# Masks at another point of TensorE's order, counts split by part, a wait of the row loads moved, late scatters without pacing

**Profiler page.** The page is one execution under the profiler, slowest core; times in us unless marked ns, Lnnn a source line. Parts: engine busy times, 40 slices in busy tenths (PEclk is TensorE's granted clock), DMA queues, the critical chain, the costliest instruction groups (busy, mean ns, idle before and its releaser), DMA issues.

```text
span 3203.0 us, 63127 instructions
## 1 busy us (share of the span) xinstructions
PE 2639.2 (82%) x20446; PEld 1933.0 (60%) x20446; DVE 2388.3 (75%) x4644; ACT 1867.7 (58%) x6123; POOL 2112.2 (66%) x1876
## 2 busy tenths in 40 slices
PE   4446666888888888872571799999999999999998
PEld 2224443555555555541340688888888887888888
DVE  7999989999999999872880455555555556888887
ACT  0334447888888888871460455555555555666663
POOL 6688878878877878777777688888888881000000
PEclk8556767999999999996675899999999999999999
DMA  3656564556555555566998999999999997777761
GB/s 98 190 170 184 171 185 130 176 172 183 169 173 182 170 175 182 169 186 199 283 285 244 335 361 359 360 360 362 369 358 359 359 362 236 222 222 222 223 196 42
DMA packets 551829, 751.11 MB, mean 235 GB/s; under 512 B 192202, under 2 KB 427806, under 8 KB 551498
## 3 DMA queue, kind: packets, MB, share of 16 engines
q1 hardware_dynamic: 422458, 439.00, 45.5%
q0 software_dynamic: 96160, 291.60, 24.5%
q10 hardware_dynamic: 32880, 16.39, 1.7%
HBM read 500.16 MB, written 246.06 MB: 233 GB/s over the span
## 4 chain that ended last, share of the span: by engine, by line
PE 48%; POOL 25%; issue 10%; DVE 8%; DMA 5%; ACT 2%; SPq 1%; POOLq 0%; DVEq 0%; ACTq 0%
POOL table_s L615 24%; PE bank L1622 13%; PE bank L1649 12%; PE bank L1631 7%; PE bank L1640 6%; PE bank L1616 3%; DVE parts L849 3%; DMA ring<-sources 3%; PE bank L1997 1%; DMA table_s<-ring,place 1%; PE bank L987 1%; PE bank L940 1%; DVE row_base L790 1%; PE bank L1989 1%; PE bank L1045 1%
## 5 line engine op out<-in xcount | busy, mean ns | idle before, releaser
L615 POOL DMA_INDIRECT table_s<-ring,place x1612 | 1886.6, 1170 | 507.5 <-issue 457.7
L694 ACT ACTIVATE row_base<-row_base 128x196 f32<-128x196 f32 x1414 | 495.8, 355 | 156.4 <-DVE row_base L786 156.4
L1725 DVE TENSOR_REDUCE gmax<-bank 128x1 f32<-128x384 f32 (+1 forms) x400 | 301.4, 754 | 280.9 <-PE bank L1622 271.5
L1684 ACT COPY exT<-bank 128x384 f32<-128x384 f32 x596 | 268.0, 483 | 404.6 <-PE bank L1640 402.8
L1622 PE MATMUL bank<-kT,G 128*128 128x512 f32 (+2 forms) x1192 | 473.5, 506 | 0.3 <-ACT kT L1677 0.3
L1649 PE MATMUL bank<-kv_rows,exT 128*128 128x129 f32 x3576 | 465.9, 275 | 0.1
L1649 PEld LDWEIGHTS bank<-kv_rows,exT 128*128 128x128 f32 x3576 | 431.5, 192 | 0.5 <-issue 0.5
L733 ACT CAST work<-bank 128x392 bf16<-128x392 f32 x784 | 353.7, 501 | 131.6 <-PE bank L1026 119.8
L1045 PE MATMUL bank<-parts,work 128*128 128x384 bf16 x2401 | 425.8, 328 | 0.0
L1677 ACT COPY kT<-bank 128x384 f32<-128x384 f32 x596 | 274.9, 485 | 242.1 <-PE bank L1631 240.4
L1631 PE MATMUL bank<-ident,kv_rows 128*128 128x128 f32 x1788 | 298.2, 279 | 92.5 <-DMA kv_rows<-table_s 92.0
(11 more groups left out here) (299 smaller groups left out, 3909.3 us busy)
## 6 DMA issues: line engine op xcount, KB each, us to landing
kv_rows<-table_s SPq DMA_DIRECT2D x196, 816.0 KB
ring<-in_kv SPq DMA_DIRECT2D x278, 512.0 KB
kv_rows<-table_s SPq DMA_DIRECT2D x204, 408.0 KB, 4.0
ring<-in_kv POOLq DMA_DIRECT2D x124, 512.0 KB, 7.1
table_s<-ring,place POOLq DMA_INDIRECT x1612
G<-G_dram SPq DMA_DIRECT2D x400, 64.0 KB
G_dram<-gst ACTq DMA_DIRECT2D x50, 256.0 KB, 4.3
x_dram<-xres ACTq DMA_DIRECT2D x5, 640.0 KB, 6.1
```

The source lines that it names most:

```text
L615: pool.indirect_dma_start(out=m["table_s"], out_offset=bass.IndirectOffsetOnAxis(ap=m["place"][0:n, i, k:k + 1], axis=0), in_=m["ring"][0: ...
L694: last = nc.scalar.activation(at, at, ACT.Identity, accum_out=m["place_f"][:, i % 2, h * STREAMS // 2 + k:h * STREAMS // 2 + k + 1])
L1725: dve.tensor_reduce(gmax, of_scores(n), AX_X, ALU.max).then_inc(m["reduced"], 1)
```

**Old kernel.**

| | before |
|---|---|
| median of 3 runs | 3203.19 us (3201.43 to 3203.5) |
| the profiled execution's own time; its span | 3204.71 us; 3203.0 us |
| PE busy | 2639.2 us (82%) |
| DVE busy | 2388.3 us (75%) |
| POOL busy | 2112.2 us (66%) |
| ACT busy | 1867.7 us (58%) |
| first matmul of the scatter stage (line 1050) | at 77.73 us |
| first row scattered | at 88.15 us |
| layer 1's first load of rows from the table | at 1771.29 us |
| last indirect scatter starts | at 2655.1 us |

**Computes.**

```python
h = jnp.maximum(_layernorm(x), 0.0)
q = (h @ Wq + bq).reshape(n, heads, d_head)
k = (k_edges @ Wk + bk).reshape(e, heads, d_head)
v = (v_edges @ Wv + bv).reshape(e, heads, d_head)
score = jnp.einsum('ehd,ehd->eh', q[dst], k) * scale    # dst = the edge's source node
seg_max = jax.ops.segment_max(score, dst, num_segments=n)
ex = jnp.exp(score - seg_max[dst])
denom = jax.ops.segment_sum(ex, dst, num_segments=n)
agg = jax.ops.segment_sum((v * (ex / denom[dst])[..., None]).reshape(e, dim), dst, num_segments=n)
return x + agg @ Wo + bo
```

**Patch.** In the counting stage the copies of keys and source numbers move from before the one-hots to after the second part's spread. Reduction, spread and PE's sums are done for each part by itself, and the row bases of the first part wait for the first part's sums alone. In layer 1 the masks of a unit become a function of their own: in the first pass they are issued between the two halves of that unit's keys, in the second pass a unit earlier, ahead of the sums. SyncE waits for the late scatters at unit 201 instead of unit 196. POOL scatters the late rows without waiting for PE's sums.

```diff
@@ -116,7 +116,7 @@
 COLUMNS = 4
 OTHERS = 2
 TURNS = 3
-POOL_STEPS = (114, 136)
+POOL_STEPS = (110, 136)
 SENT_BY = ((0, 0), (56, 38), (STEPS, 114))
 LATE = POOL_STEPS[1] + KRING
 OUT_RING, OUT_LAG = 4, 2
@@ -124,12 +124,10 @@
 KEY_RING = 3
 AMONG = 3
 BATCH_T, GSTS = 10, 4
-ROWS_EVERY = 23 / 8
-AHEAD = {"l1_summed": 2}
 FUSED = 1
 assert USED <= COLS and COLS % (2 * SC) == 0 and COLS % HC == 0 and HOT_STEPS == 2 * NT + 1 and PAD_KEY // P >= TILES
 assert TILES < KW and 4 * GW <= 512 and GROUPS_T % HC == 0 and HOTS_K % 2 == 0 and 2 * KW_NODES >= 8 + 7 and N // 8 * 8 <= N < P * P
-assert (STEPS - POOL_STEPS[1]) * ROWS_EVERY <= STILES and STILES % 2 == 0 and GW % 2 == 0
+assert STILES % 2 == 0 and GW % 2 == 0
 X_OVERWRITTEN = -(-3 * COLS // D)
 SHIFT_STEPS = -(-(NT * PARTS + 4 * HEADS) // STREAMS)
 assert BATCH_T < X_OVERWRITTEN <= N // P and HC * (P + GW) <= X_OVERWRITTEN * D and SHIFT_STEPS <= POOL_STEPS[0]
@@ -357,13 +355,6 @@
     for w in range(2):
         last = dve.tensor_copy(m["los"][:, :, w], whole)
     c(last)
-    c(dve.memset(m["keys_t"][:, STEPS - 1, :, :], float(PAD_KEY)))
-    for first, end in ((0, SHORT), (SHORT, STREAMS)):
-        at, n = stream(first)
-        for w in range(2):
-            dve.tensor_copy(m["keys_t"][:, 0:n, first:end, w], tiles[:, at:at + (end - first) * n].rearrange("p (s i) -> p i s", i=n))
-        dve.tensor_copy(m["sources"][:, 0:n, first:end], m["raw"]["src"][:, at:at + (end - first) * n].rearrange("p (s i) -> p i s", i=n))
-
     for q in range(STREAMS):
         first, n = stream(q)
         k = q % 2
@@ -382,10 +373,18 @@
             c(dve.tensor_tensor(m["own"][:, part * 2 + h, :, :, :].rearrange("p s c l -> p (s c) l"),
                                 m["bank"][part * 2 + h][0:HM, 0:half * HN].rearrange("p (x l) -> p x l", l=LOS),
                                 column(m["same"][0:HM, :, :].rearrange("p s c -> p (s c)"), [HM, half * HG, LOS]), ALU.mult))
-    c(dve.tensor_reduce(m["own_lo"][:, :, :], m["own"][:, :, :, :, :].rearrange("p h s c l -> p (h s) l c"), AX_X, ALU.add))
-    shape = [HM, 2 * STREAMS, HIS, LOS]
-    dve.tensor_tensor(m["spread"][:, :, :, :], m["own_lo"][:, :, :].rearrange("p s (a l) -> p s a l", a=1).to_broadcast(shape),
-                      m["delta"][:, :].rearrange("p (a h b) -> p a h b", a=1, b=1).to_broadcast(shape), ALU.mult).then_inc(m["spread_ready"], 1)
+    shape = [HM, STREAMS, HIS, LOS]
+    for part in range(2):
+        of = slice(part * STREAMS, (part + 1) * STREAMS)
+        c(dve.tensor_reduce(m["own_lo"][:, of, :], m["own"][:, 2 * part:2 * part + 2, :, :, :].rearrange("p h s c l -> p (h s) l c"), AX_X, ALU.add))
+        dve.tensor_tensor(m["spread"][:, of, :, :], m["own_lo"][:, of, :].rearrange("p s (a l) -> p s a l", a=1).to_broadcast(shape),
+                          m["delta"][:, :].rearrange("p (a h b) -> p a h b", a=1, b=1).to_broadcast(shape), ALU.mult).then_inc(m["spread_ready"], 1)
+    c(dve.memset(m["keys_t"][:, STEPS - 1, :, :], float(PAD_KEY)))
+    for first, end in ((0, SHORT), (SHORT, STREAMS)):
+        at, n = stream(first)
+        for w in range(2):
+            dve.tensor_copy(m["keys_t"][:, 0:n, first:end, w], tiles[:, at:at + (end - first) * n].rearrange("p (s i) -> p i s", i=n))
+        c(dve.tensor_copy(m["sources"][:, 0:n, first:end], m["raw"]["src"][:, at:at + (end - first) * n].rearrange("p (s i) -> p i s", i=n)))
     tile_hots(m, dve, 0)
     dve.wait_ge(m["src_counted"], 1)
     part_base(m, dve, c, 0).then_inc(m["row_base_ready"], 1)
@@ -418,6 +417,7 @@
 
 def second_rows(m, dve, c):
 
+    dve.wait_ge(m["src_counted"], 2)
     c(part_base(m, dve, c, 1))
     for b in range(RANK_BANKS):
         one = slice(P // RANK_BANKS * b, P // RANK_BANKS * b + 1)
@@ -443,11 +443,12 @@
 
 def spread_sums(nc, m, pe):
 
-    pe.wait_ge(m["spread_ready"], 1)
     for q in range(0, 2 * STREAMS, 2):
+        pe.wait_ge(m["spread_ready"], q // STREAMS + 1)
         last = pe.matmul(m["bank"][q // 2][:, 0:2 * HIS * LOS], m["ones"][0:HM, :], m["spread"][:, q:q + 2, :, :].rearrange("p s h l -> p (s h l)"),
                          start=True, stop=True)
-    last.then_inc(m["src_counted"], 1)
+        if q + 2 in (STREAMS, 2 * STREAMS):
+            last.then_inc(m["src_counted"], 1)
     pe.wait_ge(m["row_base_ready"], 1)
 
 
@@ -594,7 +595,7 @@
         eng.dma_start(m["ring"][0:TAIL, u, STREAMS - 1, 0:2 * D], m["kv"][P * W:E, :]).then_inc(loaded[u], 16)
 
 
-def scatter_rows(m, pool, i, paced):
+def scatter_rows(m, pool, i):
 
     u, first = i % KRING, STREAMS - columns(i)
     for j in (i + 1,) if LATE <= i + 1 < STEPS else ():
@@ -609,9 +610,6 @@
         pool.wait_ge(m["keys_ready"], i - LATE + 1)
     for k in range(first, STREAMS):
         n = TAIL if i == STEPS - 1 and k == STREAMS - 1 else P
-        if paced:
-            name, per_step, since = paced
-            need(pool, m[name], int(((i - since) * STREAMS + k) * per_step / STREAMS) - AHEAD[name])
         pool.indirect_dma_start(out=m["table_s"], out_offset=bass.IndirectOffsetOnAxis(ap=m["place"][0:n, i, k:k + 1], axis=0),
                                 in_=m["ring"][0:n, u, k, :], in_offset=None).then_inc(m["rows_sent"][u], 16)
 
@@ -755,7 +753,7 @@
         pool.memset(m["ring"][:, :, :, ONE_AT:], 1.0).then_inc(m["ones_ready"], 1)
         pool.wait_ge(m["ones_ready"], 1)
         for i in range(POOL_STEPS[0]):
-            scatter_rows(m, pool, i, None)
+            scatter_rows(m, pool, i)
             for b in gathers.get(i, ()):
                 if b == 0:
                     pool.wait_ge(m["starts_ready"], 1)
@@ -1582,7 +1580,7 @@
             sp.wait_ge(m["G_stored"][v], len(range(v, NT, GSTS)) * 16)
         sp.wait_ge(m["x_stored"], NT // BATCH_T * 16)
         for n in range(UNITS):
-            if n == STILES:
+            if n == STILES + PART_USUAL[0]:
                 for i in range(STEPS, STEPS + KRING):
                     sp.wait_ge(m["rows_sent"][i % KRING], sent_before(i))
             rows(n)
@@ -1603,17 +1601,23 @@
 
     def gpsimd(pool):
         for i in range(POOL_STEPS[1], STEPS):
-            scatter_rows(m, pool, i, ("l1_summed", ROWS_EVERY, POOL_STEPS[1]))
+            scatter_rows(m, pool, i)
             if POOL_STEPS[1] < i < STEPS - KRING + 1:
                 load_rows(m, pool, i + KRING - 1, m["late_loaded"])
 
     def tensor(pe):
+        def masks(n):
+
+            out = of_scores(n)
+            pe.wait_ge(m["l1_hot"], n + 1)
+            need(pe, m["exp_ready"], n - 1)
+            for j in range(unit(n)[2] * SGC):
+                pe.matmul(out[:, j * P:(j + 1) * P], m["others"][:, ring(n, OTHERS), j, :], m["out_b"][:, :], start=(j % 4 == 0), stop=False, skip_group_check=True)
+
         def score(n):
             out, wide = of_scores(n), unit(n)[2]
-            pe.wait_ge(m["l1_hot"], n + 1)
-            need(pe, m["exp_ready"], n - 1)
-            for j in range(wide * SGC):
-                pe.matmul(out[:, j * P:(j + 1) * P], m["others"][:, ring(n, OTHERS), j, :], m["out_b"][:, :], start=(j % 4 == 0), stop=False, skip_group_check=True)
+            if n == 0:
+                masks(n)
             pe.wait_ge(m["copied"], number["keys", n] + wide)
             pe.wait_ge(m["G_loaded"][ring(n, GSLOTS)], 16 * (n // GSLOTS + 1))
             keys = m["kT"][:, :, :].rearrange("p h e -> p (h e)")[:, halves(n)[0] * SGE:(halves(n)[0] + wide) * SGE]
@@ -1630,6 +1634,8 @@
                 for j in range(SGC):
                     last = pe.transpose(turned[e % TURNS][:, j * P:(j + 1) * P], m["kv_rows"][:, slot(n) + h, j, 0:D], m["ident"][:, :])
                 last.then_inc(m["turned"], 1)
+                if h == 0 and n > 0 and unit(n)[0] == "first":
+                    masks(n)
 
         def weights(n):
             pe.wait_ge(m["exp_ready"], n + 1)
@@ -1659,6 +1665,8 @@
                     keys(i)
                 else:
                     weights(i)
+            if n + 1 < UNITS and unit(n + 1)[0] != "first":
+                masks(n + 1)
             for i in summed_after(n):
                 add_up(i)
         weights(UNITS - 1)
```

**Predicted.** It took the first part's counts to bound the head, and PE, then late scatters and full DMA, to bound layer 1's first pass. 3203 - 11 (head) - 27 (layer 1) = 3165 us, between 3150 and 3186.

**Outcome.** Change in run time: -1.8%.

The kernel after takes 3147.63 us (median of 8 runs, 3144.81 to 3149.22), the kernel before in the same comparison 3203.57 us (median of 8, 3201.43 to 3206.34). The ratio is 0.9823, 95% interval 0.9813 to 0.9834: 56 us less. The profiled execution has a span of 3149.6 us, 53.4 us less than that of before, and the traces split it in two.

The account below looks back on a forecast made before the run.

Parts of the forecast that it names:

- The hole in PE's order: Layer 1's first pass: masks fill PE's weight-load wait between key halves, saving 0.19 us per unit, 37 us over 195.
- layer 1 keeps about 27 us: Layer 1's first pass: of 37 us gained by moving the masks, about 10 us are lost waiting for late rows.
- that cost of 10 us: Layer 1: POOL's scatters end only 15 us earlier, PE arrives 37 us earlier and waits; DMA gives the same bound.
- the head: Counting stage: copies and second-part work fill DVE's wait; row bases at 59.6 instead of 70.65 us, about 11 us kept.
- the masks' term: Layer 1's first pass: masks moved into PE's hole between key halves, 0.19 us less per unit, 37 us over 195.
- The second pass: Layer 1's second pass: no such hole for the masks to fill, so no gain expected.
- The rival by which the kernel would have become slower: Layer 1: unpaced scatters take DMA share from PE's rows, stalling PE over 38 us; about 3215 us, slower chance 0.03.

**Why the prediction was wrong.**

**Outcome and main cause.** The change gave 56 us (ratio 0.9823) where 38 us were forecast, 3165 us with 3150 as the lower bound; 3147.6 us lies under it. The main cause is the place of the masks in the first pass of layer 1. With the masks alone put back the kernel took 3196.38 us, 45 us more by the ratios; with the masks alone moved in the kernel before it took 3168.05 us, 42 us less than before (a chip where before took 3208.28 us).

**The hole in PE's order: right in kind, a fifth too small.** The prediction took the 40.6 us that PE's weight loads waited for ACT's copy of the weights, between the halves of the keys, and forecast 0.19 us a unit, 37 us (the 194 waits give 0.21 us each; why it took 0.19 it doesn't say). The masks do fill that hole (keys from 0.84 to 0.66 us of PE's time a unit, and the wait's line is gone). But the score matmuls, which no longer follow the masks, take 1.29 in place of 1.34 us, and a unit goes from 4.52 to 4.28 us: 0.24 us, 45 us over the pass in the traces. Why scores are shorter behind the sums than behind the masks was not tried.

**The step that failed: "layer 1 keeps about 27 us".** From the 37 us of the masks the prediction took 10 off again: POOL would end its late scatters only 15 us earlier than before, near 2640 us, PE would run into this at the first unit that needs those rows, and DMA, at a share of 1.00 and 358 GB/s, gave the same bound. Layer 1's first pass gained 45 us; that cost of 10 us did not appear, and none of its three parts held.
- POOL's last scatter came at 2594.0 us, 61 us earlier: 8 by the earlier start of layer 1, 15 by the missing wait (11.8 when it was put back), and the other 38 by speed, 375 scatters in 600 us where there were 358 (1.60 in place of 1.68 us each, over some 520). POOL had been counted as an engine with a speed of its own. It isn't: a scatter that starts during DVE's one-hot of a unit (the comparison that makes the unit's mask) lasts until 0.84 us after it, POOL's copies of source numbers are held too, and how long they are held depends on where in the one-hot they start. About as many scatters are held in both kernels (92 and 93), but for 0.46 and 0.32 us each, and of the copies 35 of 44 before and 21 of 46 after. With the masks alone put back it is 358 scatters again, with the new masks and the pacing put back 375: the masks' place sets POOL's speed, by way of the loop's timing, and the pacing doesn't.
- What counts is not when PE needs the late rows but when SyncE asks for them, and SyncE runs some 14 us ahead of PE, so that a hold is hidden. With pacing and SyncE's early wait put back, SyncE stood still 12.6 us longer than usual and PE lost 3.5 us more in waits; the time was 3156.85 us, about 5 us more by the ratios, hardly beyond the measurement. The kernel before shows it too: its load of unit 196 was held some 9 us by POOL's last scatter, and PE didn't wait.
- DMA at a share of 1.00 was not full. The same 600 us carry 381 GB/s after, 362 before, and PE has no wait for rows inside the pass in either.

Without those 10 us the sum, with 11 and 37 us, would have been 3155 us; with 45 us for the first pass and 8 for the head it is 3150 us. So of the 18 us between forecast and result 10 are this step, 8 are the size of the masks' term, and 3 go the other way at the head; the other 3 us are the difference between 56 us by the medians and 53.4 us by the spans.

**The head: right, and about the size.** 11 us were forecast. The scatter stage starts 11.4 us earlier, as worked out (DVE at the row bases at 59.27 us, forecast 59.6). The row bases wait for DVE's own work alone, since PE's sums of the first part start at 50.15 us and are over by 53.84 us. The prediction halved PE's 12.3 us for them, but they took 3.7 us, at a mean granted clock of 0.74 where the sums of before ran at 0.50; nothing hung on it. At layer 1's first load of rows 8.2 us are left in this pair of traces. That is within what one trace leaves open: over the three traces with each counting stage that load comes at 1762.1 us on average in place of 1773.6 us, 11.5 us apart. With the counting stage alone put back the kernel took 3163.82 us, 12 us more by the ratios and 7 us by the spans.

**The second pass: nothing, as forecast.** From 2700 to 2900 us PE issues 1553 matmuls before and 1552 after. Moving the masks ahead of the sums there neither helps nor hurts.

**Pacing and SyncE's wait: little.** Together about 2 (spans) to 5 us (ratios). In the three traces with the early wait the load of unit 196 comes 2.8 to 2.9 us after the start of POOL's last scatter. In the kernel after that would be near 2596.8 us (an estimate), and SyncE issues this load at 2596.6 us, so the missing pacing alone might have been enough; the two were not tried one by one. The diff also moved the step at which the layer-0 stage takes over from 114 to 110. The prediction passed over it. PE comes to layer 1 earlier and waits 128.5 in place of 87.2 us for the first rows there; it was not tried alone.

The rival by which the kernel would have become slower, unpaced scatters that take the share of the rows PE reads, did not show: PE's only waits for rows are the first one and one of 4.2 us (4.8 before), where the second pass starts.

**What to carry to other kernels.**

Look for an engine at 100% busy that still waits in its weight loads: an independent group of matmuls, placed at the point of the wait, took the hole out of every turn of the loop here. When a bound on the new time comes from another engine's finish, ask whether that engine's speed depends on the loop that is being changed, and count the lead of the queue that issues the loads before charging the wait to the end. Don't read a DMA share of 1.00 as a bandwidth limit before you have found somebody who waits for the data: here 5% more went through at the same share.

**What the hardware showed that was not expected.**

- POOL's indirect scatters and DVE's one-hot (fp32 inputs in SBUF, bf16 out, 0.96 us) get in each other's way in one direction: 0.99 us for a scatter that starts outside, and an end at 0.84 us after the one-hot for one that starts inside, in all five traces. A one-hot that starts during a scatter isn't held (0.96 us), and neither is the scatter (0.98 us). The Trainium skill (SBUF — State Buffer, "A bandwidth-pool intuition that's wrong (but worth ruling out)") describes this as a lock of a shared port pair, by which POOL cannot write descriptors until DVE is done, rather than a shared bandwidth. The timelines agree with blocking to the end of DVE's instruction; which port it is they don't show. The time after it differs: the same section of the Trainium skill has a DMA that overlaps a tensor_copy "blocked until DVE-end + ~115 ns", and here a scatter ends 0.84 us after the one-hot. POOL's copy ends 0.05 us after it.
- The two loops fall into step: eight scatters take three units, 13.56 us at a unit of 4.52 us and 12.85 us at 4.28 us. So a shorter PE turn made POOL 5% faster, although DVE held more one-hots in the same time (140 in place of 133 in 600 us). All traces with new masks have the short turn, so whether its length does it or the one-hot's place in the turn was not separated.
- DMA's busy share stood at 1.00 at 362 GB/s and at 1.01 at 381 GB/s.
- POOL's stage before layer 1 is not the same length in kernels that are alike up to there: layer 1's first load came at 1771.29 us in the kernel before, at 1777.68 us with only the masks moved and at 1771.95 us with the old counting stage put back; at 1763.12, 1763.55 and 1759.67 us in the three with the new counting stage. Kernels alike up to there differ by up to 6.4 us, so a change of that size in this stage can't be read from one trace here.
